# Attention of layer 0: the next group's keys computed ahead of the first key tile's scores

### Which function is being tuned?

```python
x = layer_norm(hidden_states, ln1_w, ln1_b)
q = (x @ q_w + q_b).reshape(B, LQ, H, HD).transpose(0, 2, 1, 3)
k = (encoder_hidden_states @ k_w + k_b).reshape(B, LK, H, HD).transpose(0, 2, 1, 3)
v = (encoder_hidden_states @ v_w + v_b).reshape(B, LK, H, HD).transpose(0, 2, 1, 3)
scores = jnp.einsum('bhqd,bhkd->bhqk', q, k) * scale
scores = jnp.where(mask, scores, mask_value)
attn = jax.nn.softmax(scores, axis=-1)
out = jnp.einsum('bhqk,bhkd->bhqd', attn, v)
...
out = out @ cproj_w + cproj_b
hidden = out + residual
```

### What does the change do?

On TensorE, the call of `keys` for the next group, with that of `queries` before it in the fourth group of a sample, stands ahead of the four quarters of `kt` = 0 instead of behind them. The other engines' programs are as they were.

```diff
             for kt in range(KT):
                 made = range(MAX_AT[kt], MAX_AT[kt + 1]) if nx else range(0)
                 ready = (b, g, kt - 1) if kt else (*before(b, g), KT - 1)
+                if kt == 0 and nx:
+                    if g == FT - 1:
+                        queries(*nx, base)
+                    keys(*nx, base)
                 for quarter in range(4):
                     if quarter < 2:
                         scores(b, g, kt, quarter)
@@ -1302,10 +1306,6 @@
                         weigh(*ready)
                     for i in made[len(made) * quarter // 4:len(made) * (quarter + 1) // 4]:
                         maximum(*nx, i, base)
-                if kt == 0 and nx:
-                    if g == FT - 1:
-                        queries(*nx, base)
-                    keys(*nx, base)
```

### What did one profiled run look like?

The page is one execution under the profiler, slowest core; times in us unless marked ns, Lnnn a source line. Parts: engine busy times, 40 slices in busy tenths (PEclk is TensorE's granted clock), DMA queues, the critical chain, the costliest instruction groups (busy, mean ns, idle before and its releaser), DMA issues. The chain is left out here.

```text
span 4686.1 us, 50715 instructions
## 1 busy us (share of the span) xinstructions
PE 3937.3 (84%) x16610; PEld 1763.5 (38%) x16610; DVE 3118.0 (67%) x3761; ACT 1501.4 (32%) x1721; POOL 1729.4 (37%) x927
## 2 busy tenths in 40 slices
PE   6989989869997888886765998898988788888668
PEld 2333333347762233332552333343333223233246
DVE  4767666542325888985664867677775488898754
ACT  1333232322111232222321545445454122232232
POOL 1655555720004656663540000000000356666454
PEclk7999999989998999998886999999999789999889
DMA  3111111110010000001024141322310200000000
GB/s 132 52 35 53 35 55 38 29 73 1 0 57 23 24 16 24 16 24 54 18 97 86 42 89 19 86 52 52 75 24 1 75 20 24 16 24 19 13 37 27
DMA packets 74024, 191.64 MB, mean 41 GB/s; under 512 B 12016, under 2 KB 34288, under 8 KB 67760
## 3 DMA queue, kind: packets, MB, share of 16 engines
q1 hardware_dynamic: 69744, 163.34, 12.4%
q0 software_dynamic: 4032, 25.17, 1.6%
HBM read 144.82 MB, written 42.99 MB: 40 GB/s over the span
## 5 line engine op out<-in xcount | busy, mean ns | idle before, releaser
L2418 DVE TENSOR_REDUCE gq_mx<-gq_dve_bank 128x1 f32<-128x512 f32 x1024 | 659.0, 686 | 133.3 <-PE gq_dve_bank L2198 98.9
L2593 ACT ACTIVATE gq_probs<-gq_score 128x1024 f32<-128x1024 f32 x512 | 506.6, 1023 | 500.8 <-PE gq_score L2216 498.4
L1592 POOL TENSOR_TENSOR at_total<-at_total,at_probs 128x1024 f32<-128x1024 f32 x192 | 449.5, 2376 | 68.0 <-ACT at_probs L1552 68.0
L1552 ACT ACTIVATE at_probs<-at_score 128x1024 f32<-128x1024 f32 x256 | 250.8, 1021 | 589.5 <-PE at_score L1264 537.5
L737 POOL TENSOR_TENSOR L1tm_states<-L1tm_states,L1tm_r 128x1024 f32<-128x1024 f32 x128 | 301.4, 2354 | 249.6 <-DVE L1tm_states L480 249.4
L737 POOL TENSOR_TENSOR L3tm_states<-L3tm_states,L3tm_r 128x1024 f32<-128x1024 f32 x128 | 301.3, 2354 | 249.5 <-DVE L3tm_states L480 249.3
L2198 PE MATMUL gq_dve_bank<-gq_k_st,gq_q_st 48*128 48x512 f32 x1024 | 256.8, 498 | 126.3 <-DVE gq_mx L2418 98.3
L1433 DVE TENSOR_REDUCE at_mx<-at_dve_bank 128x1 f32<-128x512 f32 x512 | 316.6, 684 | 46.1 <-PE at_dve_bank L1247 44.0
L2102 POOL CAST gq_q_hi<-gq_qf 128x512 fp32r<-128x512 f32 x16 | 9.7, 609 | 814.1 <-DVEq L2405 814.1
L480 DVE TENSOR_TENSOR_SCAN L1tm_states<-L1tm_w,L1tm_kv_bank 128x1024 f32<-128x1024 f32 x128 | 292.0, 2281 | 24.7 <-PE L1tm_out_bank L338 16.7
L480 DVE TENSOR_TENSOR_SCAN L3tm_states<-L3tm_w,L3tm_kv_bank 128x1024 f32<-128x1024 f32 x128 | 292.0, 2281 | 23.4 <-PE L3tm_out_bank L338 15.4
(11 more groups left out here) (405 smaller groups left out, 7732.3 us busy)
## 6 DMA issues: line engine op xcount, KB each, us to landing
at_k_st<-k_parts SPq DMA_DIRECT2D x48, 256.0 KB, 4.4
gq_q_st<-q_parts SPq DMA_DIRECT2D x96, 128.0 KB, 4.4
at_ctxT<-context SPq DMA_DIRECT2D x4, 2048.0 KB, 7.1
k_parts<-at_k_part SPq DMA_DIRECT2D x16, 512.0 KB, 2.6
L1tm_v_st<-v_parts SPq DMA_DIRECT2D x16, 512.0 KB, 3.5
L1cm_mask_b<-L_mask SPq DMA_DIRECT2D x4, 2048.0 KB, 7.1
gq_ctxT<-context POOLq DMA_DIRECT2D x4, 2048.0 KB, 9.5
gq_mask<-L_mask POOLq DMA_DIRECT2D x16, 512.0 KB, 5.3
```

The source lines that it names most:

```text
L1552: nc.scalar.activation(probs[i % 4][:], score[unit][:], ACT.Exp, scale=SCALE).then_inc(score_free, 1)
L1592: nc.gpsimd.tensor_tensor(heads, probs[unit][:] if kt == 1 else heads, probs[i % 4][:], ALU.add)\
L2418: nc.vector.tensor_reduce(mx[:, h, qt, half:half + 1], full(base)[:], AX_X, ALU.max).then_inc(dve_free, 1)
L2593: nc.scalar.activation(probs[i % 4][:], score[unit][:], ACT.Exp).then_inc(score_free, 1)
```

### What were the times without the change?

| what | value |
|---|---|
| median of 3 executions | 4692.05 us (4690.46 to 4697.64) |
| profiled execution, its time | 4687.77 us |
| its span | 4686.1 us |
| TensorE / VectorE / GpSimd / ScalarE busy | 84% / 67% / 37% / 32% |
| L1433, the maxima on VectorE | x512, 684 ns each |
| 93 to 900 us, in this attention: TensorE / VectorE / GpSimd busy | 732.52 / 536.77 / 489.77 us |

### Did it help?

The kernel needs nearly the same time, 0.18% more.

| | before | with the change |
|---|---|---|
| median | 4691.86 us (4685.27 to 4699.40, 20 runs) | 4700.07 us (4690.46 to 4716.21, 20 runs) |
| ratio | | 1.0018, 95% interval 1.0011 to 1.0026 |
| profiled execution, its time / span | 4687.77 / 4686.1 us | 4707.88 / 4706.2 us |
| attention of layer 0 ends | 964.9 us | 971.1 us |

The change makes the kernel slightly slower, by 8 us, where 15 us less were forecast; 4700 lies outside the range of 4667 to 4690. (The ends of stages, and the intervals further down, are taken from the starts and ends of single instructions in the traces.)

A forecast was written before the change was run, and what follows sets the result against it. Layer 0's attention was taken as bound by the start of VectorE's maxima, which waits for keys. 4692 - 23 (key waits) + 8 (low clock at three passages) = 4677 us, range 4667 to 4690.

The forecast's parts named there:

- the start of the maxima sets the end of the group: Layer 0's attention: VectorE reads 32 maxima a group nearly without a gap, 21.9 us, so their start decides the group's end.
- The predicted 2 us: Layer 0's attention: keys ready 2.0 us sooner, so each of 11 groups was to gain 2.0 us.
- The key wait: TensorE's wait for the next group's stacked keys, 24.0 us in 11 waits; each 2.1 us wait nearly vanishes.
- The count of groups: Layer 0's attention: 11 groups at 2.0 us and the first group at 1.0 us give 23 us.
- the forecast's own prices: Gain per group in layer 0's attention: 2.0 us each, 1.0 us for the first group, which has no weighting.
- the forecast's 23 - 8 = 15: Expected gain of 23 us from key waits, less 8 us lost at the three passages to a new sample.
- The passages: Three passages to a new sample: TensorE idles about 7.5 us, low clock lasts some 5 us further; 8 us lost in three.
- The strongest way to slower: Low clock through the keys, 8 us lost per passage; new exponential waits halve ordinary groups' 23 us: 4704 us; slower 0.08.

The follow-up runs named there:

- the second trace of the changed kernel: The changed kernel run once more, unaltered, beside the kernel before on one chip: 4703.88 us, ratio 1.0021.

### Why was the prediction wrong?

**The main cause.** Before TensorE can turn a group's score maxima, VectorE combines them: a 0.18 us maximum of two SBUF inputs. With the change the maxima finish 0.3 to 2.2 us sooner after the turn before them in 13 of 15 groups, but the combining then mostly ended only with the last of GpSimd's unbroken row of additions: it lasted 3.7 to 5.5 us in eight of 16 groups, and in the old order 3.7 to 4.1 us in three. In a sample's fourth group, the passage to the next sample, it began 2.25 us sooner (at 292.58 us) and lasted 5.53 us instead of 0.68. With the change and the combining made a reduction of one input, the attention ended at 942.8 us instead of 971.1 and the kernel took 4674.05 us, against 4694.85 for the kernel before on that chip; the same edit in the old order moved the attention by only 3 us (964.9 to 961.9).

**The failed step: "the start of the maxima sets the end of the group".** The forecast checked that VectorE reads the maxima without gaps and stopped there. (It took 32 x 684 ns = 21.9 us for them, but they overlap a little: 29 took 17.84 us, all 32 of a second group 20.0 us. No term of its sum rests on that.) What ends the preparation is the combining, and in the second group of the first three samples that was pinned to GpSimd already. GpSimd's row of 14 additions lasts 32.8 us there and starts with the exponentials of the second key tile, which keep their place in the order. In the kernel before, GpSimd began 15.83 us after the turn at 137.29 us, ended 32.84 us later, and the next turn followed after 0.16 us (15.83 + 32.84 + 0.16 = 48.83):

```profile
153.12 4.67 POOL L1592 TENSOR_TENSOR at_total<-at_probs 128x1024 f32<-128x1024 f32 x2 [15.68 <-ACT at_probs L1552]
157.75 28.21 POOL L1592 TENSOR_TENSOR at_total<-at_total,at_probs 128x1024 f32<-128x1024 f32 x12
182.33 3.66 DVE L1438 TENSOR_TENSOR at_mxc<-at_mx 128x16 f32<-128x16 f32 x1
186.12 0.39 PE L1254 MATMUL at_dve_bank<-at_ident,at_mxc 128*16 128x128 f32 x2 [1.13 <-DVE at_mxc L1438]
```

With the change this is 16.71 + 32.85 + 0.16 = 49.72 us. The predicted 2 us could not appear in these groups. The intervals from one turn to the next, summed by kind of group ("one input" is the edit of the combining):

| groups (number) | before | change | before, one input | change, one input |
|---|---|---|---|---|
| very first (1) | 50.4 | 49.6 | 50.4 | 48.5 |
| second of a sample (4) | 195.0 | 198.9 | 190.8 | 189.1 |
| third of a sample (4) | 210.7 | 213.3 | 208.2 | 206.9 |
| fourth, the passage (3) | 170.7 | 176.0 | 172.0 | 167.1 |
| first of a sample, with the projection (3) | 186.6 | 181.5 | 189.6 | 179.7 |
| sum | 813.4 | 819.4 | 810.9 | 791.1 |

Apart from the very first group, only the first groups of a sample gained with the change alone (5.1 us in three): there the combining begins during the last addition of GpSimd's row, lasts 1.8 us before and after, and TensorE does not wait for it at the turn.

**The key wait: right.** TensorE's wait for the next group's keys was said to vanish nearly, since 2 us of work now lie between the keys and the first maximum. It fell from 24.0 us in 11 waits to 6.0 us in 4, and the sum of weights and the second tile's scores kept their order. In two groups much of it stayed: 1.5 us of 3.0 in the very first, and 2.25 us, where it had been 1.94, in the second group of the last sample. There the write of the keys to memory took 4.8 us instead of 2.6; why it did is not known.

**The count of groups: mis-sized.** The 11 waits were taken for 11 ordinary groups at 2 us, with 1 us more for the very first. They are the very first group, the three passages, and seven ordinary ones; the third groups of a sample never waited for keys. By the forecast's own prices that is 7 x 2 + 1 = 15 us, not 23. Nor did the seven give 2 us each. With one input in both orders the four second groups gained 1.7 us together and the three first groups of a sample 9.9 us. So it is luck that the attention then gained 19.1 us, near the forecast's 23 - 8 = 15: it is made up otherwise, as the next points show.

**The passages: wrong in sign by themselves.** 8 us were charged for a low clock that would last longer after 7.5 us of idle time. The idle time came as forecast (7.55 us), but the clock recovered hardly later: in the first passage the queries took 6.03 us against 5.93, the keys 7.03 in both, and the three passages' queries together 18.58 us against 17.35, 1.2 us. With the combining of one input in both orders the passages got 172.0 - 167.1 = 4.9 us shorter. With two inputs they got 5.4 us longer, as the maxima there now ended 5.4 to 5.5 us ahead of the end of GpSimd's row instead of 3.0.

**What the forecast left out: the clock after the key wait.** TensorE's clock was a cost of the change in the forecast, and it was also a gain. In the old order the key wait of 2.2 us at each passage was followed by a low clock while the first maxima were made. These are the 5.3 us from the first maximum of the first passage, before and then with the change (PE, PEld, DVE, ACT and POOL busy, then PE's granted clock as a share of full speed, 0.68 and 1.00):

```profile
272.70:278.00 5.30, 5.24 (x20) 1.41 (x21) 3.02 (x5) 1.05 (x2) 5.30 (x3) 0.68 0.00 0
```

```profile
272.00:277.30 5.30, 5.05 (x27) 1.67 (x31) 4.64 (x9) 3.56 (x4) 5.30 (x4) 1.00 0.00 0
```

VectorE needed 21.6 us for the 32 maxima of each passage at that clock, and 20.0 us with the change: 1.6 us each, and 4.9 us is what the three passages gained. In the kernel before the clock fell like this after 5 of the 11 key waits, and with the old order and one input after 7; with the change it did so in one group, with either combining. By an estimate from VectorE's time for the 32 maxima, 9.5 of the 19.1 us that the change was worth with one input are this clock. The traces do not show why it fell after some of these waits and not after others of the same length.

**A wait that the forecast missed.** In the second group of a sample, which begins the loop's body, TensorE takes its first bank only when all three are free (`max(n + 1, RING)`). That bank is now the keys', directly behind the queries, and VectorE must read the queries first: 0.92 to 1.02 us, 3.8 us in four. Before, the scores and the weighting covered it. It stands also in the run with the change and one input, which is one reason why the second groups gained so little there. Its removal wasn't tried.

**The strongest way to slower named the wrong engines.** It had the clock and new waits for ScalarE's exponentials give the time back. Neither did as the first mover. The clock joined as a consequence: after a wait of 2.9 to 3.2 us for the combining the queries took 5.4 to 6.5 us instead of 3.70 in one group outside the passages in the first trace of the changed kernel and in four in a second, and in none with one input.

### What carries over to other kernels?

When a wait is shortened, follow the work behind it to the first instruction that another engine can hold, and see whether that one is already pinned; here a 0.18 us instruction that lasts 0.5 to 4 us in the old trace said so. A VectorE instruction with two SBUF inputs beside a GpSimd that ran without a pause was such a pin, and a reduction with one input over the same data wasn't (0.19 us in all 16 groups). Count a wait in the trace group by group before multiplying its price by a number of groups, and look at the granted clock behind it: the wait's price includes what TensorE does slowly afterwards.

### What did the runs show that was not expected?

- The combining (a 0.18 us maximum of two SBUF inputs) often didn't slip in at the next end of a GpSimd addition. It ended either with the addition under way or only with the last of the row, in one passage after the ends of three additions (5.53 us). How long before an addition's end it began doesn't decide which: begun 0.65 us ahead it ended with that addition in the kernel before (0.68 us), begun 0.31 us ahead it lasted 4.95 us in the second trace of the changed kernel. VectorE's multiplication of two SBUF inputs early in the row (L1454) got in at the first end, and mostly delayed the next addition by 0.45 us (2.80 in place of 2.35). What makes the difference isn't settled.
- The stage of the grouped queries, whose program is the same in all kernels, took 1193.8 and 1195.8 us in the traces with the old order, 1209.3, 1206.1 and 1204.3 us with the new one (the last with the one-input combining), and 1199.3 us with the new one outside the passages; the MLP between took 418.1 and 418.2 against 420.3 to 421.0 us. The granted clock is lower there: these are the kernel before, then with the change, in windows over the two stages (PE, PEld, DVE, ACT and POOL busy, PE clock, DMA share, GB/s):

```profile
966.70:1384.80 418.10, 394.55 (x1600) 303.98 (x1600) 145.04 (x188) 90.78 (x116) 21.66 (x4) 0.97 0.05 21
2438.80:3632.50 1193.70, 1009.72 (x6208) 402.20 (x6208) 828.69 (x1339) 553.61 (x584) 45.92 (x62) 0.93 0.26 58
```

```profile
972.90:1394.00 421.10, 399.32 (x1600) 306.76 (x1600) 145.03 (x188) 90.77 (x116) 21.66 (x4) 0.96 0.05 21
2445.40:3654.60 1209.20, 1025.60 (x6208) 407.75 (x6208) 829.10 (x1339) 553.46 (x584) 45.90 (x62) 0.92 0.26 57
```

  One trace of each kernel is too little to say that a stage's order moves the clock of a later one. The verdict doesn't hang on it, since with the one-input combining this stage was as long (1204.3 us) and the kernel still 20.8 us faster than before.
